# Another order of the self-attention part's stages, in a decoder layer on eight cores

**Profile.** One profiled execution on the slowest core, in us unless ns is written; L12 is line 12 of the kernel. 1 busy time (PEld: TensorE's weight loads), 2 busy tenths in 40 slices (PEclk: granted clock), 3 DMA queues, 4 the chain that ended last, 5 costly groups with the idle time before them and its releaser, 6 DMA issues. The chain is left out here.

```text
span 392.0 us, 9960 instructions; the slowest of 8 cores (390.1 to 392.5 us)
## 1 busy us (share of the span) xinstructions
PE 358.2 (91%) x3040; PEld 316.1 (81%) x3040; DVE 343.6 (88%) x1440; ACT 264.0 (67%) x872; POOL 212.1 (54%) x345
## 2 busy tenths in 40 slices
PE   1768899999999999999999898869999999999896
PEld 0757888798889888888888668558988989899796
DVE  4599999999999998999899973888989999898592
ACT  2663499846989578786798996675554957664141
POOL 0197369674678648686857782645273137207023
PEclk9979899999999999999999999978999999999999
DMA  7950300020002000000210003000011001000000
GB/s 186 323 157 0 82 2 3 2 83 1 2 3 80 3 2 3 1 2 3 58 39 2 3 5 116 17 24 14 2 30 38 2 17 27 28 2 2 28 2 27
DMA packets 9775, 13.87 MB, mean 35 GB/s; under 512 B 4252, under 2 KB 7164, under 8 KB 9596
## 3 DMA queue, kind: packets, MB, share of 16 engines
q1 hardware_dynamic: 9724, 13.25, 11.6%
HBM read 11.70 MB, written 1.05 MB: 33 GB/s over the span
## 5 line engine op out<-in xcount | busy, mean ns | idle before, releaser
L458 POOL TENSOR_TENSOR s_sm<-s_sm,s_rinv 128x512 f32<-128x512 f32 x64 | 65.1, 1041 | 33.7 <-DVE s_rinv L935 33.7
L621 ACT ACTIVATE s_sm<-s_sm,s_nm 128x256 f32<-128x256 f32 x128 | 63.4, 501 | 8.3 <-DVE s_nm L926 8.1
L926 DVE CUSTOM_DVE_ANT_0 s_sm<-s_ps,s_mb 128x256 f32<-128x256 f32 x128 | 46.4, 418 | 2.6 <-issue 1.5
L1564 ACT ACTIVATE w_raw<-w_raw,nmx 128x120 f32<-128x120 f32 x112 | 42.5, 383 | 3.7 <-PEq L215 3.7
L1945 PE MATMUL x_ps<-x_x2th,wh 128*128 128x256 f32 (+1 forms) x136 | 40.2, 295 | 1.7 <-DVE x_x2tl L1672 1.5
L635 ACT ACTIVATE s_pt<-s_ps 128x512 f32<-128x512 f32 x64 | 35.0, 597 | 6.1 <-PE s_ps L967 3.7
L1945 PE MATMUL x_ps<-x_x2tl,wh 128*128 128x256 f32 (+1 forms) x136 | 38.2, 281 | 0.0
L1945 PE MATMUL x_ps<-x_x2th,wl 128*128 128x256 f32 (+1 forms) x136 | 38.2, 281 | 0.0
L1506 POOL TENSOR_TENSOR x_hrl<-x_hf,x_hrh 128x256 fp32r<-128x256 f32 x32 | 23.0, 734 | 27.4 <-ACT x_hrh L1620 27.3
L1146 PE MATMUL s_ps<-idn,s_sm 128*128 128x128 f32 x256 | 34.3, 275 | 0.2 <-DVE s_on L949 0.2
L967 PE MATMUL s_ps<-s_pt,s_va 128*64 128x256 f32 x256 | 32.2, 388 | 0.4 <-ACT s_pt L635 0.4
(11 more groups left out here) (239 smaller groups left out, 1268.9 us busy)
## 6 DMA issues: line engine op xcount, KB each, us to landing
w_raw<-in_w SPq DMA_DIRECT2D x8, 385.0 KB, 4.4
s_sm<-in_w SPq DMA_DIRECT2D x2, 512.0 KB, 6.9
s_pt<-in_w SPq DMA_DIRECT2D x2, 512.0 KB, 7.0
w_raw<-in_w SPq DMA_DIRECT2D x1, 1024.0 KB, 5.8
s_pt<-in_w SPq DMA_DIRECT2D x2, 384.0 KB, 7.1
s_g1t<-in_w SPq DMA_DIRECT2D x2, 384.0 KB, 9.1
x<-in_x SPq DMA_DIRECT2D x1, 768.0 KB, 10.3
out_dram<-x_ob SPq DMA_DIRECT2D x3, 256.0 KB, 2.1
```

The source lines that it names most:

```text
L458: nc.gpsimd.tensor_tensor(two, two, rinv[:, u % DEEP, 2 * j:2 * j + 2].unsqueeze(2) .broadcast_to([P, 2, L]), ALU.mult).then_inc(pr_ready[ ...
L621: ins = nc.scalar.activation(sm[:, u % DEEP, h, :], sm[:, u % DEEP, h, :], ACT.Exp, bias=nm[:, u % DEEP, h:h + 1], scale=-1.0, accum_out=r ...
L926: ins = nc.vector.tensor_tensor_reduce(out=sm[:, u % DEEP, h, :], in0=fb.bank(s)[:, i * L:(i + 1) * L], in1=mb[:, t, :], scale=-SCALE, sca ...
L1564: ins = nc.scalar.activation(lm[:, t, h, :], lm[:, t, h, :], ACT.Exp, bias=nmx[:, t, h:h + 1], scale=-1.0, accum_out=sm[:, t, h:h + 1])
```

**Old kernel.**

| what | value |
|---|---|
| median of 3 runs | 395.32 us (394.65 to 425.76) |
| the profiled execution: its time / its span | 394.96 us / 392.0 us |
| spans of the 8 cores | 390.1 to 392.5 us |
| PE (TensorE matmul) busy | 358.2 us, 91% |
| DVE (VectorE) busy | 343.6 us, 88% |
| ACT (ScalarE) busy | 264.0 us, 67% |
| POOL (GpSimd) busy | 212.1 us, 54% |

**Reference program.**

```python
# x: (32, 256, 256); ctx_1024: (32, 120, 256)
x = x + _L0_attn_ref(_layernorm(x), ...)    # 16 heads, 4 key/value heads, D = 64
x = x + _L0_xattn_ref(_layernorm(x), ctx_1024, ctx_1024, fside_BxSxS2_0, mask_BxSxS2_ik1, ...)
x = x + _L0_ffn_ref(_layernorm(x), ...)     # 8 experts, 2 of them per row
# inside _L0_attn_ref:
I = jnp.einsum('blh,blhs->bls', sigmoid(x @ Wwi), sigmoid(qI @ kI + bi))
_, idx = jax.lax.top_k(I, 64)               # 64 keys for each query
p = jax.nn.softmax(q @ k[idx] * SCALE); out = p @ (v[idx] * sigmoid(x @ Wvg + bvg))
out = (out * sigmoid(x @ Wog + bog)) @ Wo
```

**Change tried.** Only the list SELF_ORDER changes. It holds the same stages, each once, in another order; no instruction, size, buffer or count is different, and CROSS_ORDER, the list of the second block, stays. Its head and its tail, before and after:

```diff
@@ -144,65 +144,65 @@
 SELF_ORDER = ordered("""
-    a_ns.0.0 a_ns.0.1 a_ns.0.2 a_ns.0.3 a_ns.0.4 a_norm.0 a_xn.0 w_split.0.0 a_xt.0 w_split.0.1 w_split.0.2 a_wt.0
-    w_split.0.3 w_split.0.4 w_split.0.5 a_iq.0 a_ik.0 a_vg.0.0 a_vg.0.1 a_s0.0.0 a_si.0.0 b_pj.0.0.0 a_s0.0.1 a_s0.0.2
-    a_s0.0.3 a_th.0.0.0 w_split.0.6 b_pj.0.0.1 b_pj.0.1.0 a_m0.0.0 a_s1.0.0 a_r0.0.0 a_m0.0.1 a_th.0.0.1 a_th.0.1.0
-    a_ns.1.0 a_s1.0.1 w_split.0.7 a_ns.1.1 a_r0.0.1 a_s1.0.2 a_th.0.1.1 a_s1.0.3 w_split.0.8 w_split.0.9 a_m1.0.0
-    a_m0.0.2 a_si.0.1 a_r0.0.2 a_r1.0.0 a_m0.0.3 b_kx.0.0 a_m1.0.1 a_r1.0.1 a_norm.1 a_r0.0.3 a_m1.0.2 a_m0.0.4
...
-    b_m.3.5.0 b_t.3.3.0 b_t.3.3.1 b_m.3.5.1 y_norm.3 x_kb.3.0 x_kb.3.1 b_s.3.5 x_q.3.0 x_q.3.1 w_next.3.3 b_w0.2
-    b_h.3.0 b_m.3.6.0 b_e.3.5 b_m.3.6.1 x_s.3.0.0.0 x_s.3.0.0.1 b_h.3.1 b_m.3.7.0 b_m.3.7.1 b_n.3.5 b_e.3.6 b_s.3.6
-    b_s.3.7 x_s.3.0.1.0 x_s.3.0.1.1 x_e.3.0.0 b_g.3.2 b_e.3.7 x_l.3.0.0 b_h.3.2 b_h.3.3 b_t.3.4.0 b_t.3.4.1 b_o.3.2
-    x_l.3.0.1 b_g.3.3 b_o.3.3 x_l.3.1.0 b_t.3.5.0 b_t.3.5.1 y_xn.3 b_n.3.6 b_n.3.7 x_s.3.1.0.0 x_s.3.1.0.1 b_g.3.4
-    b_g.3.5 b_o.3.4 b_o.3.5 x_s.3.1.1.0 x_s.3.1.1.1 x_e.3.0.1 b_h.3.4 b_h.3.5 x_l.3.1.1 w_next.3.4 b_t.3.6.0 y_xt.3
-    b_t.3.6.1 b_g.3.6 b_g.3.7 b_t.3.7.0 b_t.3.7.1 b_o.3.6 b_o.3.7 x_e.3.1.0 y_ct.3 b_h.3.6 b_h.3.7 y_q.3.0 y_q.3.1
-    x_e.3.1.1 b_w1a.3 b_w0.3 b_w1b.3
+    a_ns.0.0 a_ns.0.1 a_ns.0.2 a_ns.0.3 a_ns.0.4 a_norm.0 a_xn.0 w_split.0.0 a_xt.0 w_split.0.1 w_split.0.2
+    w_split.0.3 w_split.0.4 w_split.0.5 a_ik.0 a_iq.0 a_vg.0.0 a_vg.0.1 a_wt.0 b_pj.0.0.0 a_th.0.0.0 a_s0.0.0
+    w_split.0.6 a_si.0.0 b_pj.0.0.1 a_s0.0.1 a_s0.0.2 a_s0.0.3 a_m0.0.0 a_th.0.0.1 a_r0.0.0 b_pj.0.1.0 a_m0.0.1
+    a_s1.0.0 a_r0.0.1 a_s1.0.1 w_split.0.7 a_ns.1.0 a_s1.0.2 a_m0.0.2 a_s1.0.3 a_r0.0.2 a_th.0.1.0 a_m1.0.0 a_th.0.1.1
+    a_m0.0.3 a_r1.0.0 a_si.0.1 a_r0.0.3 b_kx.0.0 a_ns.1.1 w_split.0.8 a_m1.0.1 a_m0.0.4 a_r1.0.1 b_qx.0.0 a_r0.0.4
...
+    b_m.3.5.1 x_q.3.0 b_s.3.5 x_kb.3.0 w_next.3.3 x_kb.3.1 x_s.3.0.0.0 b_t.3.3.0 b_t.3.3.1 b_n.3.5 x_q.3.1 b_m.3.6.0
+    b_m.3.6.1 b_s.3.6 b_s.3.7 x_s.3.0.0.1 x_l.3.0.0 b_w0.2 b_m.3.7.0 b_e.3.5 b_m.3.7.1 x_e.3.0.0 b_e.3.6 x_s.3.0.1.0
+    x_s.3.0.1.1 b_g.3.2 b_t.3.4.0 b_h.3.0 b_h.3.1 b_e.3.7 b_h.3.2 b_t.3.4.1 b_o.3.2 x_l.3.0.1 b_n.3.6 y_xn.3 b_h.3.3
+    b_t.3.5.0 b_g.3.3 b_t.3.5.1 x_l.3.1.0 x_e.3.0.1 x_s.3.1.0.0 x_s.3.1.0.1 b_g.3.4 b_n.3.7 b_g.3.5 x_s.3.1.1.0
+    x_s.3.1.1.1 b_o.3.3 b_o.3.4 b_o.3.5 x_l.3.1.1 w_next.3.4 b_t.3.6.0 b_t.3.6.1 y_xt.3 b_g.3.6 b_t.3.7.0 b_t.3.7.1
+    b_h.3.4 b_g.3.7 b_h.3.5 b_h.3.6 b_h.3.7 b_o.3.6 b_o.3.7 y_q.3.0 y_q.3.1 b_w1a.3 y_ct.3 b_w0.3 x_e.3.1.0 b_w1b.3
+    x_e.3.1.1
 """)
```

More of the change, by code:

```diff
@@ L152 @@
[L152 to L196, removed]
@@ L197 @@
-    b_w1a.2 y_ns.3.4 b_m.3.3.0 b_m.3.3.1 b_m.3.4.0 w_next.3.1 w_next.3.2 b_t.3.1.0 b_t.3.1.1 b_n.3.3 b_m.3.4.1 b_w1b.2
-    b_o.3.0 b_o.3.1 b_e.3.3 b_g.3.0 b_e.3.4 x_kv.3 b_n.3.4 b_g.3.1 b_qx.3.3 x_xt.3 b_t.3.2.0 b_t.3.2.1 b_kx.3.3
-    b_m.3.5.0 b_t.3.3.0 b_t.3.3.1 b_m.3.5.1 y_norm.3 x_kb.3.0 x_kb.3.1 b_s.3.5 x_q.3.0 x_q.3.1 w_next.3.3 b_w0.2
-    b_h.3.0 b_m.3.6.0 b_e.3.5 b_m.3.6.1 x_s.3.0.0.0 x_s.3.0.0.1 b_h.3.1 b_m.3.7.0 b_m.3.7.1 b_n.3.5 b_e.3.6 b_s.3.6
-    b_s.3.7 x_s.3.0.1.0 x_s.3.0.1.1 x_e.3.0.0 b_g.3.2 b_e.3.7 x_l.3.0.0 b_h.3.2 b_h.3.3 b_t.3.4.0 b_t.3.4.1 b_o.3.2
@@ new lines @@
+    w_split.0.6 a_si.0.0 b_pj.0.0.1 a_s0.0.1 a_s0.0.2 a_s0.0.3 a_m0.0.0 a_th.0.0.1 a_r0.0.0 b_pj.0.1.0 a_m0.0.1
+    a_s1.0.0 a_r0.0.1 a_s1.0.1 w_split.0.7 a_ns.1.0 a_s1.0.2 a_m0.0.2 a_s1.0.3 a_r0.0.2 a_th.0.1.0 a_m1.0.0 a_th.0.1.1
+    a_m0.0.3 a_r1.0.0 a_si.0.1 a_r0.0.3 b_kx.0.0 a_ns.1.1 w_split.0.8 a_m1.0.1 a_m0.0.4 a_r1.0.1 b_qx.0.0 a_r0.0.4
+    a_m1.0.2 a_m0.0.5 w_split.0.9 a_r1.0.2 a_ns.1.2 a_r0.0.5 a_ns.1.3 a_m1.0.3 a_ns.1.4 a_m0.0.6 a_r1.0.3 a_r0.0.6
+    a_m1.0.4 b_og.0.0 a_m0.0.7 a_r1.0.4 a_norm.1 a_r0.0.7 b_og.0.1 a_m1.0.5 a_xn.1 b_mk.0.0 b_s.0.0 a_r1.0.5
@@ new lines @@
+    b_pj.0.1.1 b_m.0.0.0 b_m.0.0.1 b_og.0.2 a_m1.0.6 b_og.0.3 a_xt.1 b_pj.0.2.0 b_pj.0.2.1 b_e.0.0 b_kx.0.1 a_r1.0.6
+    b_qx.0.1 b_s.0.1 a_m1.0.7 a_vg.1.0 a_r1.0.7 b_n.0.0 b_mk.0.1 a_vg.1.1 b_m.0.1.0 b_m.0.1.1 a_iq.1 b_m.0.2.0
+    b_m.0.2.1 b_e.0.1 b_s.0.2 b_n.0.1 a_ik.1 b_pj.0.3.0 a_wt.1 b_kx.0.2 b_t.0.0.0 b_t.0.0.1 b_qx.0.2 b_e.0.2
+    b_pj.0.3.1 a_si.1.0 a_th.1.0.0 b_s.0.3 b_s.0.4 b_m.0.3.0 b_m.0.3.1 b_t.0.1.0 b_t.0.1.1 a_s0.1.0 b_e.0.3 b_n.0.2
+    b_m.0.4.0 b_m.0.4.1 a_s0.1.1 b_o.0.0 b_o.0.1 a_ns.2.0 b_n.0.3 b_g.0.0 b_g.0.1 a_th.1.0.1 a_s0.1.2 b_kx.0.3
@@ new lines @@
+    b_qx.0.3 b_t.0.2.0 b_pj.1.0.0 a_s0.1.3 b_e.0.4 b_h.0.0 b_pj.1.0.1 b_t.0.2.1 b_t.0.3.0 a_m0.1.0 b_t.0.3.1 b_s.0.5
+    b_n.0.4 a_th.1.1.0 a_th.1.1.1 a_ns.2.1 b_m.0.5.0 a_si.1.1 b_h.0.1 a_r0.1.0 b_m.0.5.1 b_m.0.6.0 b_m.0.6.1 a_s1.1.0
+    a_m0.1.1 b_g.0.2 b_s.0.6 b_e.0.5 a_s1.1.1 b_e.0.6 a_ns.2.2 b_g.0.3 a_ns.2.3 a_r0.1.1 b_n.0.5 b_o.0.2 b_o.0.3
+    a_ns.2.4 a_norm.2 b_s.0.7 b_t.0.4.0 b_t.0.4.1 b_og.1.0 a_m0.1.2 a_s1.1.2 b_h.0.2 b_m.0.7.0 b_m.0.7.1 b_og.1.1
+    a_r0.1.2 b_h.0.3 a_s1.1.3 a_m0.1.3 a_m1.1.0 a_r0.1.3 a_r1.1.0 a_m0.1.4 b_pj.1.1.0 b_t.0.5.0 b_t.0.5.1 b_pj.1.1.1
@@ new lines @@
+    a_m1.1.1 a_r1.1.1 b_g.0.4 a_m1.1.2 b_qx.1.0 a_r0.1.4 b_o.0.4 b_o.0.5 a_xn.2 b_n.0.6 b_n.0.7 a_m0.1.5 b_e.0.7
+    b_g.0.5 b_og.1.2 b_pj.1.2.0 a_r1.1.2 a_r0.1.5 a_xt.2 a_m1.1.3 b_kx.1.0 a_m0.1.6 a_r1.1.3 b_kx.1.1 b_pj.1.2.1
+    a_r0.1.6 a_m1.1.4 b_t.0.6.0 b_t.0.6.1 a_ns.3.0 a_r1.1.4 a_ik.2 a_iq.2 b_h.0.4 b_h.0.5 a_m0.1.7 a_ns.3.1 b_t.0.7.0
+    a_r0.1.7 a_m1.1.5 b_t.0.7.1 a_vg.2.0 b_h.0.6 b_h.0.7 b_mk.1.0 b_g.0.6 b_g.0.7 a_th.2.0.0 a_r1.1.5 b_o.0.6 b_o.0.7
+    a_si.2.0 b_m.1.0.0 b_m.1.0.1 a_m1.1.6 a_r1.1.6 b_e.1.0 b_s.1.0 a_ns.3.2 a_m1.1.7 a_ns.3.3 a_r1.1.7 a_wt.2 b_s.1.1
@@ new lines @@
+    b_n.1.0 b_mk.1.1 a_vg.2.1 b_m.1.1.0 b_m.1.1.1 b_qx.1.1 b_w1a.0 b_w1b.0 b_pj.1.3.0 b_e.1.1 b_pj.1.3.1 b_n.1.1
+    a_s0.2.0 b_t.1.0.0 b_t.1.0.1 b_qx.1.2 b_s.1.2 b_s.1.3 b_m.1.2.0 b_m.1.2.1 b_m.1.3.0 b_m.1.3.1 a_th.2.0.1 a_s0.2.1
+    b_o.1.0 a_ns.3.4 b_n.1.2 b_e.1.2 b_e.1.3 a_s0.2.2 a_s0.2.3 b_g.1.0 a_m0.2.0 a_r0.2.0 b_kx.1.2 b_n.1.3 b_w0.0
+    a_m0.2.1 x_ns.3.0 b_t.1.1.0 b_kx.1.3 b_m.1.4.0 b_m.1.4.1 b_t.1.1.1 b_t.1.2.0 a_th.2.1.0 a_s1.2.0 a_s1.2.1 a_s1.2.2
+    a_s1.2.3 b_g.1.1 a_th.2.1.1 a_si.2.1 a_m1.2.0 a_xn.3 a_norm.3 b_s.1.4 b_o.1.1 b_t.1.2.1 b_qx.1.3 a_r1.2.0 b_e.1.4
@@ new lines @@
+    b_h.1.0 b_t.1.3.0 b_t.1.3.1 a_r0.2.1 b_og.1.3 b_og.2.0 b_n.1.4 a_m1.2.1 a_m0.2.2 a_r0.2.2 b_m.1.5.0 b_m.1.5.1
+    b_m.1.6.0 b_s.1.5 a_m0.2.3 b_s.1.6 a_r1.2.1 b_o.1.2 b_o.1.3 b_m.1.6.1 b_e.1.5 b_pj.2.0.0 b_h.1.1 a_xt.3 b_g.1.2
+    b_n.1.5 b_pj.2.0.1 b_g.1.3 a_r0.2.3 b_e.1.6 a_m0.2.4 b_og.2.1 b_t.1.4.0 a_r0.2.4 b_h.1.2 a_m1.2.2 x_ns.3.1
+    a_vg.3.0 a_r1.2.2 b_t.1.4.1 b_pj.2.1.0 b_pj.2.1.1 b_h.1.3 a_m0.2.5 b_t.1.5.0 b_t.1.5.1 b_s.1.7 b_n.1.6 a_m1.2.3
+    a_r0.2.5 b_m.1.7.0 b_m.1.7.1 b_o.1.4 b_o.1.5 a_wt.3 b_g.1.4 b_g.1.5 a_m0.2.6 b_h.1.4 a_vg.3.1 a_r0.2.6 a_r1.2.3
@@ new lines @@
+    b_pj.2.2.0 b_pj.2.2.1 a_m1.2.4 a_m0.2.7 a_r1.2.4 b_n.1.7 a_m1.2.5 b_e.1.7 a_r0.2.7 a_r1.2.5 b_kx.2.0 a_m1.2.6
+    b_kx.2.1 b_qx.2.0 a_r1.2.6 b_og.2.2 b_h.1.5 b_qx.2.1 a_iq.3 a_ik.3 b_t.1.6.0 b_t.1.6.1 b_t.1.7.0 b_t.1.7.1
+    x_ns.3.2 a_m1.2.7 a_th.3.0.0 b_mk.2.0 a_r1.2.7 b_s.2.0 x_ns.3.3 b_e.2.0 a_si.3.0 b_s.2.1 b_s.2.2 b_m.2.0.0
+    b_mk.2.1 b_m.2.0.1 b_o.1.6 b_o.1.7 b_m.2.1.0 b_m.2.1.1 b_n.2.0 b_m.2.2.0 b_e.2.1 b_g.1.6 b_m.2.2.1 b_g.1.7 b_h.1.6
+    b_h.1.7 b_n.2.1 b_e.2.2 a_th.3.0.1 b_pj.2.3.0 b_pj.2.3.1 a_s0.3.0 a_s0.3.1 a_s0.3.2 b_w1a.1 b_w1b.1 a_s0.3.3
@@ new lines @@
+    b_qx.2.2 a_m0.3.0 a_r0.3.0 a_m0.3.1 b_t.2.0.0 b_t.2.0.1 a_r0.3.1 x_ns.3.4 b_t.2.1.0 b_t.2.1.1 a_th.3.1.0 a_si.3.1
+    b_n.2.2 b_s.2.3 a_th.3.1.1 b_m.2.3.0 b_o.2.0 b_o.2.1 a_m0.3.2 b_m.2.3.1 b_g.2.0 a_r0.3.2 a_s1.3.0 b_g.2.1 a_s1.3.1
+    a_s1.3.2 x_norm.3 a_s1.3.3 b_e.2.3 a_m0.3.3 a_m1.3.0 b_t.2.2.0 a_r0.3.3 b_n.2.3 b_kx.2.2 b_kx.2.3 b_h.2.0 a_m0.3.4
+    b_w0.1 b_qx.2.3 b_t.2.2.1 b_h.2.1 b_e.2.4 b_s.2.4 b_m.2.4.0 b_s.2.5 b_s.2.6 b_m.2.4.1 b_m.2.5.0 b_m.2.5.1 b_e.2.5
+    b_o.2.2 b_n.2.4 a_r1.3.0 b_t.2.3.0 b_t.2.3.1 b_m.2.6.0 b_g.2.2 b_m.2.6.1 b_n.2.5 a_m1.3.1 a_r0.3.4 b_og.2.3
@@ new lines @@
+    a_r1.3.1 a_m0.3.5 b_h.2.2 b_og.3.0 a_m1.3.2 b_t.2.4.0 b_t.2.4.1 a_r1.3.2 a_r0.3.5 a_m1.3.3 b_e.2.6 b_e.2.7
+    b_pj.3.0.0 b_pj.3.0.1 a_r1.3.3 b_s.2.7 b_m.2.7.0 b_o.2.3 b_n.2.6 a_m1.3.4 b_o.2.4 b_h.2.3 b_m.2.7.1 a_m0.3.6
+    a_r1.3.4 a_r0.3.6 b_g.2.3 b_g.2.4 b_n.2.7 a_m1.3.5 b_pj.3.1.0 b_h.2.4 b_qx.3.0 b_t.2.5.0 b_t.2.5.1 a_r1.3.5
+    b_og.3.1 a_m0.3.7 a_m1.3.6 b_pj.3.1.1 a_r1.3.6 b_t.2.6.0 b_t.2.6.1 a_m1.3.7 b_kx.3.0 a_r0.3.7 b_t.2.7.0 b_t.2.7.1
+    b_o.2.5 b_o.2.6 b_g.2.5 b_s.3.0 b_h.2.5 b_h.2.6 a_r1.3.7 b_mk.3.0 x_xn.3 b_mk.3.1 b_g.2.6 b_e.3.0 b_m.3.0.0
@@ new lines @@
+    b_m.3.0.1 b_pj.3.2.0 b_pj.3.2.1 b_o.2.7 x_ct.3 b_g.2.7 b_m.3.1.0 b_m.3.1.1 b_h.2.7 b_s.3.1 b_e.3.1 b_n.3.0 b_n.3.1
+    y_ns.3.0 y_ns.3.1 b_og.3.2 b_og.3.3 b_pj.3.3.0 b_qx.3.1 b_kx.3.1 b_qx.3.2 b_kx.3.2 b_pj.3.3.1 b_s.3.2 b_m.3.2.0
```

(3 more changed lines are left out.)

**Outcome.** Faster: a run takes 1.3% less time than it did.

The new order takes 389.77 us (median of 4 runs, 389.54 to 390.12); the kernel before has a median of 395.0 us beside it. One of its four runs there was in the slow state (425.76 us); by fast runs alone the ratio is 0.9873, with a 95% interval from 0.9861 to 0.9885, which is a gain of 5.0 us, clear of the scatter and within 2%. The forecast was 393.3 us, with a range from 388.5 to 398.0: the time lies in the range, but the forecast gain was only 2 us.

What follows compares the result with a forecast made beforehand. The prediction took TensorE to bound the first block, with VectorE just below it and the second block unchanged. From 395.3 us it took 1.5 us at the head and 0.5 us at the tail: 393.3 us, range 388.5 to 398.0.

Steps and rivals of the forecast that it cites:

- The middle of the block has hardly any gaps; what an order can win lies at its two ends: First block, 80 to 120 us: TensorE busy 39.55 of 40 us, so reordering can gain only at head and tail.
- 1.5 us at the head, by moving `a_wt.0` (the stage with a small operation of GpSimd) behind the weight chunks: Head: GpSimd halves chunks (3.66 us) within its 17.91 us wait; rope sums come sooner, saving 1.5 of TensorE's 2.79 us wait.
- what I had counted as 0: Head's other TensorE gaps: as many new neighbours can lengthen as shorten them, so 0 us gain.
- 0.5 us at the tail from the late exponentials: First block's tail, 220 to 230 us, ScalarE full: exponentials moved behind the last projections may give 0.5 us.
- All gaps named together are 8.5 us, so over 2% is unlikely: Head and tail: removing TensorE's 6.8 + 1.7 = 8.5 us of gaps is just over 2%; chance of that gain 0.07.
- The strongest counter-case: First block: 0.5 us more waiting for VectorE per batch row (four), late exponentials add 1.5 us; about 397 us, no own chance.

**Why the prediction was wrong.**

**Where the gain came from.** The new order is 5.0 us faster (394.75 to 389.77 us; the kernel before had a median of 394.75 us over the 13 runs beside the first experiments). The runs split the gain: the new head, the first 110 of 713 stages up to about 50 us, is worth 1.8 us by itself (392.98 against 394.75 us); the new order behind the old head is worth 2.3 us (392.50 us), 3.3 us by the traces; the last 152 stages are worth nothing, since with them put back the kernel took 389.74 us. The main cause is in the middle: there matmuls of the old order start late because results of VectorE come late, and in the new order nearly none does (2.4 us of such delays from 50 to 200 us, and 0.2 us).

**"The middle of the block has hardly any gaps; what an order can win lies at its two ends": wrong, and this is the step that failed.** More than half of the gain lies behind 50 us and ahead of 190 us. I read TensorE's 39.55 busy of 40 us as full. There were two flaws in that. First, the 0.45 us of gaps in 40 us become 1.4 us over the 140 us of the middle, which the new order removes entirely (138.62 to 140.00 busy in the stretch from 50 to 190 us). Second, the end of a matmul is modelled, and matmuls overlap in the record, so a short delay lies inside busy time and doesn't show as idle. By the distances between starts the delays behind 50 us fall by an estimated 3 to 4 us, more than twice what the gaps show. Those of them that start right behind a signal of VectorE fall from 2.4 to 0.2 us; the largest part is TensorE waiting for VectorE to have masked the logits and freed their bank, 1.4 to 0.1 us. They follow the order of the middle and not the head: 2.4 us with the new head on the old rest, 0.2 us with the old head ahead of the new rest. These sums are worked out from the traces; no run takes one of these waits away alone.

**Was it VectorE's load?** Only in part; it is more a matter of when its results come. With 9.2 us of VectorE's work left out of the second half of the key choice in three of the four rows, the old order won 1.2 us (393.73 us) and stayed 4.3 us behind the new one under the same relief (389.41 us); the head accounts for some 1.8 us of that. The delays behind the masked logits fell only from 1.4 to 1.1 us in it. That leaves the order itself, probably above all where the masking stands against the matmuls that need its bank. Which stages do it stays open, as no run moved them alone, and so does whether part of it is the other banks that the results get.

**"1.5 us at the head, by moving `a_wt.0` (the stage with a small operation of GpSimd) behind the weight chunks": near in total by luck, wrong in the means.** The head is worth 1.8 us, but with this one stage moved in the old order the kernel took 394.65 against 394.75 us. The sum for which TensorE waits was held not only by GpSimd's 3.66 us of halving but also by VectorE's half of the rope, which comes 2.7 us after GpSimd is ready; it started 0.8 us earlier, and the rest of the head used that up. In the new head VectorE's part moves ahead too (`b_pj.0.0.0` ahead of `a_s0.0.0`), and the wait falls from 2.79 to 0.51 us. A further change is in what I had counted as 0: VectorE starts to normalise the second row's input 2.0 us earlier (39.5 to 37.5 us, median of the cores), and the 2.09 us wait for it is gone. Other gaps grew in their place, so that TensorE's idle time from 20 to 50 us stays at 6.8 to 7.0 us; which of the moves makes the 1.8 us is not isolated.

**The granted clock at the head was left out of the sum.** In the kernel before, four of eight cores had a mean granted clock of 0.83 from 40 to 50 us, as TensorE spent part of the stretch at the lower level (1.2 GHz); the other four had 1.00. The four slower ones reach the third row's normalisation 1.3 to 1.5 us later after the second's (41.3 to 41.4 us against 39.9 to 40.0), and begin the second block at 242.9 to 243.5 us, the others at 241.3 to 242.0. As the time is that of the slowest core, this counts. Two cores of the kernel before, core 3 and core 2:

```profile
40.00:50.00 10.00, 9.56 (x83) 9.04 (x84) 10.00 (x43) 5.38 (x19) 4.20 (x6) 1.00 0.31 81
```

```profile
40.00:50.00 10.00, 9.48 (x71) 9.19 (x71) 9.23 (x37) 4.47 (x16) 3.25 (x5) 0.83 0.36 80
```

TensorE looks as busy on both cores, but on core 2 it starts 12 matmuls fewer. With the new head none of the eight cores shows 0.83 in that stretch, in any of the four kernels that have it; with the old head it is four of eight in three kernels and one of eight where only `a_wt.0` was moved. In the kernel before TensorE waits 2.09 us for the second row's input up to 40.84 us, just ahead of the fall of the clock, and in the new head it doesn't. But all eight cores of the kernel before have that wait, and only four the lower clock, so the wait alone doesn't decide it. With the new head alone all eight cores begin the second block at 239.7 to 240.9 us. In the median that is 1.2 us ahead of the four cores of the kernel before without the lower clock near 41 us, and 2.7 us ahead of the four with it. So part of the head's gain on the slowest core goes with the clock; whether the new head causes that, no run isolates.

**"0.5 us at the tail from the late exponentials": wrong, 0.** With the old tail put back on the new order the kernel took 389.74 us, no more than with the new one. Over the last 40 us of the block TensorE's idle time is 3.2 us before and 3.3 us after.

**"All gaps named together are 8.5 us, so over 2% is unlikely": the outcome held, but not for that reason.** The gaps named were those at the two ends, and most of the gain came from outside them, from delays in the middle that the sum didn't hold. That the gain stayed under 2% was partly luck. The strongest counter-case, new waits of TensorE for VectorE and a late second block, didn't come: the waits got fewer.

**What to carry to other kernels.**

TensorE, which the profile showed 99% busy in the middle, was still held up. So with an engine whose busy time is modelled, compare how many instructions it starts in a long stretch, or the distances between their starts, before calling a stretch full. When one stage in a list is moved because an engine waits at it, look at every producer of what it makes next: here VectorE's part came almost as late, and 0.8 of 3.7 us was left. Splice two orders at points where they hold the same set of stages: one head on the other's rest tells within two runs which part of a rearrangement pays.

**What the runs showed of the hardware.**

VectorE's small operations can be held for most of a GpSimd operation. In the kernel before, near 192 us, two operations on 128x2 elements took 0.49 and 0.96 us; their like take 0.17 us. VectorE, and then GpSimd in the same stretch:

```profile
192.40 0.49 DVE L669 TENSOR_SCALAR s_var<-mv 128x2 f32<-128x2 f32 x1
192.92 0.96 DVE L671 TENSOR_SCALAR s_nt<-s_var 128x2 int32<-128x2 int32 x1
```

```profile
191.83 2.03 POOL L458 TENSOR_TENSOR s_sm<-s_sm,s_rinv 128x512 f32<-128x512 f32 x2
```

The second ends as GpSimd's pair ends, at 193.9 us. The Trainium skill, "SBUF — State Buffer", section "SBUF: two separate sides", says that VectorE and GpSimd share one port pair as an exclusive lock, held for the whole instruction; the trace agrees. Durations of VectorE's operations over 60 ns above the usual of the same operation sum to 2.6 us in the first block before and to 0.4 us after (mean of the cores). What all of them cost the kernel is not isolated. Those in the last part cost nothing: with the old list of the last 152 stages put back on the new order, the holds are 1.7 us and the time is that of the whole change (389.74 and 389.77 us).

The same program shows different mean granted clocks on different cores in the same stretch (in the kernel before four at 0.83, four at 1.00, from 40 to 50 us). The four at 0.83 are 1.3 to 1.5 us later at the next normalisation.
